# The last two parts of a two-layer transformer: feed-forward from the raw residual, and cross attention of layer 1 in another order

**Profile.** The page is one execution under the profiler, slowest core; times in us unless marked ns, Lnnn a source line. Parts: engine busy times, 40 slices in busy tenths (PEclk is TensorE's granted clock), DMA queues, the critical chain, the costliest instruction groups (busy, mean ns, idle before and its releaser), DMA issues.

```text
span 415.0 us, 7748 instructions; the slowest of 8 cores (413.3 to 415.0 us)
## 1 busy us (share of the span) xinstructions
PE 395.9 (95%) x2858; PEld 289.9 (70%) x2858; DVE 294.7 (71%) x770; ACT 248.0 (60%) x600; POOL 105.3 (25%) x178
## 2 busy tenths in 40 slices
PE   6999999999999999999999899999999999999883
PEld 4965757566666665655668778898898888766662
DVE  3587779777687887876774445878878877793364
ACT  3344577565865667477675364775876966466250
POOL 1432101030010200002920143434545546201213
PEclk9999999999999999999999999999999999999998
DMA  6941000021000000145500300010000023001000
GB/s 176 361 144 52 1 2 2 0 90 28 2 0 2 2 0 2 30 125 171 190 23 2 102 1 27 0 28 0 2 1 2 0 78 108 2 0 32 15 17 26
DMA packets 8342, 19.13 MB, mean 46 GB/s; under 512 B 1970, under 2 KB 3504, under 8 KB 7664
## 3 DMA queue, kind: packets, MB, share of 16 engines
q1 hardware_dynamic: 8304, 18.63, 14.3%
HBM read 17.73 MB, written 0.26 MB: 43 GB/s over the span
## 4 chain that ended last, share of the span: by engine, by line
PE 81%; DVE 9%; ACT 4%; POOL 2%; DMA 1%; issue 1%; SPq 0%; POOLq 0%; DVEq 0%
PE a_ps_s L746 16%; PE a_ps_o L834 16%; PE a_ps_s L812 12%; PE t_ps_w L1429 7%; PE t_ps_a L265 6%; PE t_ps_c L1451 5%; PE a_ps_s L325 2%; PE t_ps_c L1497 2%; PE t_ps_w L1438 2%; DMA a_xt<-in_xt 1%; PE t_ps_h L1477 1%; PE l_ps L2131 1%; ACT a_probs L931 1%; PE t_ps_x L1357 1%; PE a_ps_s L331 1%
## 5 line engine op out<-in xcount | busy, mean ns | idle before, releaser
L931 ACT ACTIVATE a_probs<-a_probs,a_negmax 128x1024 f32<-128x1024 f32 (+7 forms) x128 | 98.2, 768 | 61.5 <-DVE a_negmax L989 60.8
L989 DVE CUSTOM_DVE_ANT_0 a_probs<-a_ps_s,a_hide 128x1024 f32<-128x1024 f32 (+7 forms) x128 | 88.7, 753 | 12.1 <-PE a_ps_s L812 11.9
L834 PE MATMUL a_ps_o<-a_probs,a_v_s 128*32 128x512 f32 (+3 forms) x768 | 70.8, 491 | 0.6 <-DVE a_v_s L1003 0.6
L812 PE MATMUL a_ps_s<-a_qs,a_ks 64*128 64x512 f32 (+3 forms) x576 | 59.4, 351 | 1.0 <-DVE a_negmax L989 0.5
L812 PEld LDWEIGHTS a_ps_s<-a_qs,a_ks 64*128 64x128 f32 x576 | 46.4, 185 | 19.5 <-issue 14.6
L834 PEld LDWEIGHTS a_ps_o<-a_probs,a_v_s 128*32 128x32 f32 x768 | 20.2, 109 | 31.7 <-issue 27.2
L1613 ACT ACTIVATE t_pr<-t_ps_w,t_mx 128x78 f32<-128x78 f32 x128 | 28.8, 378 | 5.8 <-DVE t_mx L1738 5.7
L746 PE MATMUL a_ps_s<-a_x_hi,a_w_hi 128*128 128x512 f32 (+1 forms) x68 | 28.3, 416 | 2.1 <-DVE a_x_lo L608 2.0
L265 PE MATMUL t_ps_a<-k_wc,t_heads 128*128 128x256 f32 x128 | 30.2, 381 | 0.0
L1451 PE MATMUL t_ps_c<-k_vw,t_pt 128*128 128x256 f32 (+1 forms) x120 | 26.9, 379 | 0.0
L746 PE MATMUL a_ps_s<-a_x_lo,a_w_hi 128*128 128x512 f32 (+1 forms) x68 | 26.4, 388 | 0.0
(11 more groups left out here) (243 smaller groups left out, 800.3 us busy)
## 6 DMA issues: line engine op xcount, KB each, us to landing
x_wkv<-in_wkv SPq DMA_DIRECT2D x3, 768.0 KB, 7.9
a_w<-in_a_w SPq DMA_DIRECT2D x8, 256.0 KB, 7.3
x_wkv<-in_w_t SPq DMA_DIRECT2D x2, 1024.0 KB, 11.5
a_xt<-in_xt SPq DMA_DIRECT2D x4, 256.0 KB, 5.9
a_wv<-in_a_wv SPq DMA_DIRECT2D x4, 256.0 KB, 8.1
x_wq_t<-in_wq_t SPq DMA_DIRECT2D x1, 1024.0 KB, 6.3
x_wout<-in_wout SPq DMA_DIRECT2D x1, 1024.0 KB, 9.9
k_wc<-in_wc SPq DMA_DIRECT2D x1, 1024.0 KB, 12.5
```

The lines of the kernel that those rows point to most:

```text
L812: mm = pe.matmul(ps_s[:, h, at:at + hi - lo], ks[rows, m % 2, a, keys], qs[m % 2][rows, b, lo:hi], start=(a, b) == (0, 0), stop=a == 1)
L834: mm = pe.matmul(ps_o[rows, lo:hi], v_s[:, i % 2, k, rows], probs[:, i % 2, c // 2, at:at + hi - lo], start=j == 0, stop=last)
L931: nc.scalar.activation(probs[:, i % 2, h, lo:lo + n], probs[:, i % 2, h, lo:lo + n], ACT.Exp, bias=negmax[:, m % 2, j, h:h + 1], scale=-1. ...
L989: nc.vector.tensor_tensor_reduce(probs[:, i % 2, h, lo:lo + n], ps_s[:, h, lo:lo + n], hide[:, 0:n], -DH ** -0.5, 3.4e38, ALU.add, ALU.min ...
```

**Starting point.**

- time, median of 3 runs (lowest to highest): 419.34 us (418.74 to 419.54)
- the profiled execution: its time / span of its slowest core: 416.8 us / 415.0 us
- spans of the 8 cores in it: 413.3 to 415.0 us
- busy in the span: TensorE, VectorE, ScalarE, GpSimd: 95%, 71%, 60%, 25%
- chain that ended last: TensorE, VectorE, ScalarE, GpSimd: 81%, 9%, 4%, 2%
- granted TensorE clock, mean of the 8 cores: 0.992 to 0.999

**Reference program.**

```python
def _layernorm(x, axis=-1, eps=1e-05):
    m = jnp.mean(x, axis=axis, keepdims=True)
    v = jnp.var(x, axis=axis, keepdims=True)
    return (x - m) / jnp.sqrt(v + eps)
...
    def _L1_xattn_ref(x, context, Wq, Wk, Wv, Wo, bo):
...
        scale = d ** (-0.5)
        q = (x @ Wq).reshape(B, Sq, h, d).transpose(0, 2, 1, 3)
        k = (context @ Wk).reshape(B, -1, h, d).transpose(0, 2, 1, 3)
        v = (context @ Wv).reshape(B, -1, h, d).transpose(0, 2, 1, 3)
        scores = jnp.einsum('bhid,bhjd->bhij', q, k) * scale
        attn = jax.nn.softmax(scores, axis=-1)
        out = jnp.einsum('bhij,bhjd->bhid', attn, v)
        out = out.transpose(0, 2, 1, 3).reshape(B, Sq, h * d)
        return out @ Wo + bo

    def _L1_ffn_ref(hidden_states, W, b, lora_down, lora_up, down_aux, up_aux):
...
        lilora_weight = up_aux @ (lora_up @ (lora_down @ down_aux))
        base = jnp.einsum('bsi,oi->bso', hidden_states, W) + b
        delta = jnp.einsum('bsi,oi->bso', hidden_states, lilora_weight)
        return base + ALPHA * delta
    x = _layernorm(x + _L0_attn_ref(...))
    x = _layernorm(x + _L0_xattn_ref(...))
    x = _layernorm(x + _L0_ffn_ref(...))
    x = _layernorm(x + _L1_attn_ref(...))
    x = _layernorm(x + _L1_xattn_ref(x, ctx_768, ...))
    x = _layernorm(x + _L1_ffn_ref(x, ...))
    return x
```

**Change tried.** The matrix w_ff gets the identity added on its diagonal (VectorE, two blocks of 128 by 128, in unit 7 of the attention stage) and then its column means subtracted: TensorE takes the means as a product with a matrix of 1/256 in turn 1 of token stage 0, VectorE subtracts them from all of w_ff. Multiplied by the residual before its normalisation, this matrix gives the centred residual times w_ff plus the centred residual itself, so that what is left to do is to multiply by the reciprocal deviation and to add the bias row, which VectorE does in one instruction. The normalised x5 and its sum with the bias row (xb5, on GpSimd) are not made any more. In cross attention of layer 1 the first maxima are taken before slot 1's normalisation, both score pieces of slot 0 go ahead of the transposes of slot 1, the sums and scalings are taken apart, and GpSimd scales slot 0's probabilities while VectorE scales slot 1's.

```diff
     def round_identity(self, nc, keep):
         nc.vector.tensor_copy(keep.ident_b[:], keep.ident[:])
+
+    def add_identity(self, nc, dve, keep):
+
+        dve.wait_ge(self.taken, 6)
+        for i in range(DC):
+            nc.vector.tensor_tensor(keep.w_ff[:, i, i * P:(i + 1) * P], keep.w_ff[:, i, i * P:(i + 1) * P], keep.ident[:],
+                                    ALU.add).then_inc(self.taken, 1)
+
+    def average(self, pe, by, ones, bank):
+
+        pe.wait_ge(self.taken, 8)
+        for i in range(DC):
+            mm = pe.matmul(bank, ones, by[:, i, :], start=i == 0, stop=i == DC - 1)
+        mm.then_inc(self.averaged, 1)
+
+    def less_average(self, nc, dve, keep, bank):
+
+        dve.wait_ge(self.averaged, 1)
+        nc.vector.tensor_tensor(keep.w_ff[:], keep.w_ff[:], bank.rearrange("p (a n) -> p a n", a=1).broadcast_to([P, DC, D]),
+                                ALU.subtract).then_inc(self.taken, 1)
+
+    def forward_ready(self, pe):
+        pe.wait_ge(self.taken, 9)
...
                 if i in (4, 5):
                     ffn.sum_weights(nc, dve, i - 4)
+                if i == 7:
+                    ready.add_identity(nc, dve, keep)
...
                 at(turn_hidden, FORWARD)
+                if u == 1:
+                    pe.wait_ge(ones, 3)
+                    start.taken(pe, first + 1)
+                    ready.average(pe, keep.w_ff, mean[:], ps_x[:, 0:D])
                 at(scores, SCORE)
...
                 if u == 1:
+                    ready.forward_ready(pe)
                     start.tensor(pe, first + 5, first + 9)
...
+                if u == 1:
+                    ready.less_average(nc, dve, keep, ps_x[:, 0:D])
                 at(soft_scores, SCORE, 0, 1)
...
                 if u == 1:
                     pool.wait_ge(start.weighed[0], start.weighed[1])
                     nc.gpsimd.memset(x3[:, :, 3:4], 1.0).then_inc(ones, 1)
+                    nc.gpsimd.memset(mean[:], 1.0 / D).then_inc(ones, 1)
...
@@ -2153,7 +2186,7 @@
             def turn_probs(pe, s):
 
                 for i in range(2):
-                    pe.wait_ge(sem["prn"], s * 2 + i + 1)
+                    pe.wait_ge(sem["prn_%d" % s], i + 1)
                     for k, (c, w) in turned_blocks(i):
                         mm = pe.transpose(turned_at(s, i, k)[0:w], pr[:, s, c:c + w], ident[:])
...
@@ -2170,9 +2203,9 @@
             @staticmethod
             def turn_x5(pe, s):
 
-                pe.wait_ge(normed[XN], s + 1)
+                pe.wait_ge(res[XN], s + 1)
                 for e in range(DC):
-                    mm = pe.transpose(ps_t[s][:, e * P:(e + 1) * P], x5[:, s, e * P:(e + 1) * P], ident[:])
+                    mm = pe.transpose(ps_t[s][:, e * P:(e + 1) * P], r[:, XN, s, e * P:(e + 1) * P], ident[:])
                 mm.then_inc(sem["x5t"], 1)
 
...
 
+        def scale_probs(engine, tensor_tensor, s, i):
+
+            _, cols, h = pieces(s)[i]
+            probs, heads = pr[:, s, cols].rearrange("p (h j) -> p h j", j=CTX), slice(h, h + HB)
+            engine.wait_ge(sem["rsum"], s * 2 + i + 1)
+            tensor_tensor(probs, probs, rsm[:, s, heads].rearrange("p (h o) -> p h o", o=1).broadcast_to([P, HB, CTX]),
+                          ALU.mult).then_inc(sem["prn_%d" % s], 1)
...
             @staticmethod
-            def norm_cross(dve, s):
-                norm(dve, XN, s, x5)
-
-            @staticmethod
             def residual_forward(dve, s):
-                residual(dve, s, YN, sem["ff"], ps_f, xb5, sem["xb5"])
+
+                dve.wait_ge(sem["ff"], s + 1)
+                dve.wait_ge(rstd_s[XN], s + 1)
+                nc.vector.scalar_tensor_tensor(r[:, YN, s, :], ps_f[s], rstd[:, XN, s, :], keep.rows[:, 3, :],
+                                               ALU.mult, ALU.add).then_inc(res[YN], 1)
+                norm_stats(dve, YN, s)
 
             @staticmethod
...
 
             @staticmethod
+            def normalise(pool, s, i):
+                scale_probs(pool, nc.gpsimd.tensor_tensor, s, i)
...
@@ -2391,8 +2435,8 @@
         step.weigh_values(pe, 1, 0)
         step.turn_x4(pe, 0)
         step.score(pe, 0, 0)
+        step.score(pe, 0, 1)
         step.turn_x4(pe, 1)
-        step.score(pe, 0, 1)
         step.score(pe, 1, 0)
         step.score(pe, 1, 1)
         fold.taken(pe, fold.N - 1)
@@ -2402,8 +2446,8 @@
         step.turn_probs(pe, 1)
         step.weigh(pe, 1)
         step.turn_x5(pe, 0)
+        step.turn_x5(pe, 1)
         step.feed_forward(pe, 0)
-        step.turn_x5(pe, 1)
         step.feed_forward(pe, 1)
 
     @block.scalar
@@ -2421,8 +2465,8 @@
         step.exponentials(act, 0, 0)
         step.turned_x4(act, 1)
         step.exponentials(act, 0, 1)
+        step.exponentials(act, 1, 0)
         step.turned_probs(act, 0)
-        step.exponentials(act, 1, 0)
         step.exponentials(act, 1, 1)
         step.turned_probs(act, 1)
         step.turned_x5(act, 0)
@@ -2437,31 +2481,35 @@
         step.residual_attention(dve, 0)
         step.norm_attention(dve, 0)
         step.residual_attention(dve, 1)
+        step.soft_scores(dve, 0, 0)
         step.norm_attention(dve, 1)
-        step.soft_scores(dve, 0)
-        step.normalise(dve, 0)
-        step.soft_scores(dve, 1)
-        step.normalise(dve, 1)
+        step.soft_scores(dve, 0, 1)
+        step.soft_sum(dve, 0, 0)
+        step.soft_sum(dve, 0, 1)
+        step.soft_scores(dve, 1, 0)
+        step.soft_scores(dve, 1, 1)
+        step.soft_sum(dve, 1, 0)
+        step.normalise(dve, 1, 0)
+        step.soft_sum(dve, 1, 1)
+        step.normalise(dve, 1, 1)
         step.residual_cross(dve, 0)
-        step.norm_cross(dve, 0)
         step.residual_cross(dve, 1)
-        step.norm_cross(dve, 1)
         step.residual_forward(dve, 0)
+        step.residual_forward(dve, 1)
         step.norm_forward(dve, 0)
-        step.residual_forward(dve, 1)
         step.norm_forward(dve, 1)
 
     @block.gpsimd
     def _(pool):
         step = layer.pool
         step.rstd_of(pool, AN, 0)
+        step.rstd_of(pool, AN, 1)
         step.add_row_attention(pool, 0)
-        step.rstd_of(pool, AN, 1)
         step.add_row_attention(pool, 1)
+        step.normalise(pool, 0, 0)
+        step.normalise(pool, 0, 1)
         step.rstd_of(pool, XN, 0)
-        step.add_row_cross(pool, 0)
         step.rstd_of(pool, XN, 1)
-        step.add_row_cross(pool, 1)
         step.rstd_of(pool, YN, 0)
         step.rstd_of(pool, YN, 1)
 

```

More of the change, by code:

```diff
@@ L421, in __init__ @@
         self.made, self.taken = t.sem("p_made"), t.sem("p_taken")
+        self.averaged = t.sem("p_averaged")
         small = ((self.qkv_t[:], src["qkv1_t"]), (self.wo_a[:], src["wo_a"]),
@@ L1294, in token_stage_0 @@
         early.sb("t0_rest", [P, 4 * D * DC])
+        mean = early.sb("t0_mean", [P, P])
         staged = Room(nc, early.at, start.wk0_lo_place)
@@ L1297, in token_stage_0 @@
         heads = Room(nc, start.top, end)
-        tail.rooms = dict(heads=heads, wc=Room(nc, wc_hi_place, early.at), xb=Room(nc, xb_place, xb_end), pt=Room(nc, pt_place, cn_place))
+        tail.rooms = dict(heads=heads, wc=Room(nc, wc_hi_place, staged.lo), xb=Room(nc, xb_place, xb_end), pt=Room(nc, pt_place, cn_place))
         with ExitStack() as over:
@@ L1994, in __init__ @@
         x4 = rooms["xb"].sb("l_x4", [P, SLOTS, D])
-        x5 = rooms["xb"].sb("l_x5", [P, SLOTS, D])
         xb4 = rooms["xb"].sb("l_xb4", [P, SLOTS, D])
-        xb5 = rooms["xb"].sb("l_xb5", [P, SLOTS, D])
         nt = rooms["xb"].sb("l_nt", [P, SLOTS, DC, P])
@@ L2029, in __init__ @@
         names = ("own_t", "own_out", "proj", "q_out", "scores_a", "max_a", "exp_a", "rsum_a", "turned_a", "pt_a_out", "o_a",
-                 "x4t", "x4t_out", "xb4", "xb5", "scores", "max", "exp", "sum", "rsum", "prn", "turned", "pt_out", "o",
+                 "x4t", "x4t_out", "xb4", "scores", "max", "exp", "sum", "rsum", "prn_0", "prn_1", "turned", "pt_out", "o",
                  "x5t", "x5t_out", "ff", "stored", "stats", "eps")
@@ L2301, in soft_scores, with soft_sum, normalise @@
             @staticmethod
[L2302 to L2307, removed]
-            @staticmethod
[L2310 to L2320, removed]
+            def soft_scores(dve, s, i):
+                part, cols, h = pieces(s)[i]
+                dve.wait_ge(sem["scores"], s * 2 + i + 1)
+                nc.vector.tensor_reduce(mx[:, s, h:h + HB], part.rearrange("p (h j) -> p h j", j=CTX), AX.X, ALU.max,
+                                        negate=True).then_inc(sem["max"], 1)
+            @staticmethod
+            def soft_sum(dve, s, i):
+                _, cols, h = pieces(s)[i]
+                heads = slice(h, h + HB)
+                dve.wait_ge(sem["exp"], s * 2 + i + 1)
+                nc.vector.tensor_reduce(sm[:, s, heads], pr[:, s, cols].rearrange("p (h j) -> p h j", j=CTX), AX.X, ALU.add).then_inc(sem["sum"], 1)
+                dve.wait_ge(sem["sum"], s * 2 + i + 1)
```

(10 more changed lines are left out.)

**Estimate beforehand.** It took the bound to be a chain of dependent steps across four engines in the last 15 us, not one engine. 1.5 + 1.1 - 0.4 = 2.2 us, from 419.34 to 417.1 us, 8 times in 10 between 416.0 and 418.4.

**Outcome.** The kernel now needs 1.2% less time.

The changed kernel takes 414.08 us (median of 4 executions, 413.82 to 414.89), the kernel before 419.36 us beside it (418.74 to 419.54). The ratio is 0.988, with a 95% interval of 0.9862 to 0.9898: 5.3 us less, where 2.2 were forecast.

The account below looks back on a forecast made before the run.

Parts of the forecast that it names:

- the forecast's mechanism: Last 15 us: the engines hand two slots to each other, the end waits for slot 1; a shorter chain saves 2.2 us.
- the feed-forward part: End of the kernel: slot 1's transposes read the raw residual at once and its last residual waits less; 1.5 us gone.
- cross attention: GpSimd scales slot 0 and the maxima come earlier, so slot 1's scaling ends near 401.7 instead of 402.80; 1.1 us gone.
- the price of the prepared matrix: Column mean and subtraction in turn 1's waits cost 0.1 us; adding the identity in the attention stage costs up to 0.3.
- the two products: Feed-forward part on TensorE: after the transposes (0.44 us), slot 0's product, then slot 1's, 1.13 us each.
- slot 1's last residual: End of feed-forward on VectorE: no longer waits 0.18 us behind slot 0's normalisation, but follows slot 0's statistics closely.
- both orders: Feed-forward: TensorE runs transposes before both products (2.7 us, not 4.1); VectorE's last residual precedes slot 0's normalisation (0.18 us wait gone).
- The base of 419.34 us: Whole kernel before the change: the time from which the forecast took its 2.2 us to reach 417.1 us.

**Why the prediction was right in direction and wrong in size.**

The forecast was 417.1 us, 2.2 less than before, with 416.0 as the lower end. The kernel took 414.08. The main cause of the faster time is the shorter chain of dependent steps at the end. From slot 1's attention residual to the last normalisation (the tail) the kernel takes 18.19 us instead of 21.19, and the stretches between the attention stage's first product of probabilities and values and that residual are as long as they were (188.02 and 187.97, 11.34 and 11.34, 156.32 and 156.32 us). That a shorter chain there makes the kernel faster was the forecast's mechanism, and it holds. Two steps failed. Its sum was 0.8 us too small (2.2 for 3.0: 0.2 in the feed-forward part, 0.2 in cross attention, 0.4 for the price of the prepared matrix), and it was taken from a time of the kernel before that did not repeat.

- **The feed-forward part, booked at 1.5 us, gave 1.7.** With this half alone, cross attention in its old order, the tail took 19.50 us instead of 21.19. The mis-sized part is mainly the two products: they were booked at 1.13 us each, one after the other, the length of a lone one, and took 1.89 us as one group, which starts while slot 1's transposes still run. So from slot 1's residual to the end of its product it took 2.22 us, where 2.7 were booked and 4.12 had been. Against that, the steps from that product's end to the last normalisation grew from 2.62 to 2.82 us, where 0.1 less was booked: slot 1's last residual, said to wait no longer, now starts 0.26 us after the product instead of 0.18. That 1.7 came out near 1.5 is in part luck, since the two errors have opposite signs.
- **What made this gain is more than the raw residual.** The forecast put it down to transposes that need no normalisation. With the raw residual and the old order of the steps the tail was 19.57 us: 1.38 us worse than with the new order, and only 0.33 better than with the cross-attention half alone (19.90). Before, that order cost nothing on TensorE, since slot 0's product was done (407.41 us) ahead of the normalisation that slot 1's transposes had to wait for (408.08). Once that wait is gone, slot 0's product stands in their way, and on VectorE slot 0's normalisation stands in the way of slot 1's last residual. The forecast did have both orders in its sum, but booked VectorE's with 0.1 us; undone, it costs 0.44 (3.26 us from the last product's end to the last normalisation instead of 2.82).
- **Cross attention, booked at 1.1 us, gave 1.3.** With this half alone, the feed-forward part as before, the tail took 19.90 us. Slot 1's last scaling of its probabilities comes 1.6 us earlier, not 1.1. But its transposes, whose first piece is scaled at 399.49, now come behind slot 0's product on TensorE and start at 400.90, and from the last scaling to the end of slot 1's product it takes 3.10 us instead of 2.80. The Trainium skill, Perfetto Trace Analysis, section Tensor Engine Instruction (MATMUL, LD_WEIGHTS), says that TensorE can pull weight loads ahead of matmuls in flight, and that the other engines work strictly in order; the trace agrees, since the loads for these transposes start at 400.69, 0.2 us ahead of them, while the transposes themselves, which are matmuls, do not pass the product.
- **GpSimd's scaling of slot 0's probabilities is worth 0.54 us of this**, measured by giving it alone back to VectorE (a tail of 18.73 us instead of 18.19). GpSimd is the slower engine, 0.70 us for 128x308 elements against 0.48, a ratio of 1.46. It still gains, since on VectorE the second scaling holds up slot 1's first maximum, and all that follows, by 0.54 us. The Trainium skill, GPSIMD Engine Reference, section 4.1 (Engine selection), sends elementwise work on a tile to VectorE, with GpSimd about twice as slow for two inputs. The trace agrees in the direction, and the factor is smaller here; which engine is right was settled by who was waiting.
- **The price of preparing the matrix, booked at 0.4 us, is nothing that shows.** The column mean (1.03 us on TensorE) and its subtraction (0.69 us on VectorE) lie in waits, of TensorE and of VectorE, that shrank from 1.07 to 0.20 us and from 1.70 to 1.03. The identity (0.49 us on VectorE) lies in a stage that takes 187.97 us against 188.02.
- **The base of 419.34 us was the step that failed most.** With every term right the forecast would have been 3.0 us less than the base, 416.3 us, still 2.3 too high. So the 5.3 us by which the two first medians differ are 3.0 us of the change and 2.3 that no stretch of the traces holds. In two later sessions the kernel before had medians of 417.5 and 417.1 us, while the changed kernel repeated its 414.1 with 413.8: 3.3 us apart, with a ratio of 0.9915 (0.9887 to 0.9943). The profile before had a hint of it: its own execution had taken 416.8 us. What lengthened the first four executions of the kernel before is open, as there is no trace of them. The later 3.3 us agree with the tail's 3.0 within their interval (2.4 to 4.7).

**What to carry to other kernels.**

Where a chain of small steps sets the end, removing one wait pays in full only if the next instruction in each engine's order can go at once: look at what stands ahead of it, and move that too. A slower engine can be the right place for a step if the faster one is what the next slot waits for. And compare kernels by the stretch that was changed, core by core: here it repeats within 0.03 us on all cores of the changed kernel, while the time of that kernel moves by up to 2.3 us from one execution to another (412.5 to 414.9). For the same reason a forecast should not rest on one small set of executions, above all where the profiled one disagrees with it, as 416.8 us did with 419.3 here.

**What the runs showed of the hardware that was not expected.**

Most of the spread between cores comes from the first 38 us, and part of it goes with TensorE's clock. In the eight traces, 13 of 64 cores have a stretch at a granted clock of 0.50 between 7 and 16 us; their first product of probabilities and values starts at 35.5 us in the median (34.8 to 37.7), that of the others at 34.1 (32.9 to 36.3). In the profiled execution of the feed-forward half alone, two cores in the same stretches (busy time and number of instructions of each engine, PEclk, DMA share, GB/s):

```profile
10.00:15.00 5.00, 5.00 (x20) 4.42 (x19) 1.75 (x3) 1.38 (x2) 1.88 (x2) 0.50 0.94 303
...
10.00:15.00 5.00, 5.00 (x37) 4.61 (x36) 3.92 (x6) 2.35 (x4) 3.82 (x4) 1.00 1.04 352
```

The first is core 1, the late one: at a granted clock of 0.50 (1.2 GHz) it got through 20 matmuls where core 4 at 1.00 (2.4 GHz) did 37. Its TensorE had been busy for 2.36 us of the five before, when core 4's was for 4.49. From 7.0 to 8.4 us it ran no matmul, still at 1.00, where core 4 ran 12, and from 8.4 us on its clock was 0.50. So it was late already when the clock fell; how much of its 4.6 us the clock made, no run separates.

The same happens in the tail. In the first profile of the kernel before, core 0 ran at 0.50 (1.2 GHz) from 408 to 411 us, after 2.35 us of matmuls in the four before, and slot 1's last product took 1.81 us instead of 1.13:

```profile
407.60 1.81 PE L2183 MATMUL l_ps<-k_w_ff,l_n 128*128 128x256 f32 x4 [0.46 <-ACT l_n L2244]
...
408.00:411.00 3.00, 1.41 (x4) 0.60 (x2) 1.44 (x5) 0.00 (x0) 0.84 (x3) 0.50 0.13 44
```

From slot 1's attention residual to the end of that product it took 19.24 us, against 18.56 in the median of the cores. In each of the three traces with the old feed-forward part the clock falls on one core of eight before its last product is done, and that core is 0.7 to 0.9 us longer there (0.5 to 0.8 to the last normalisation); in the five traces with the raw residual none of 40 is. In the second trace of the kernel before this made the slowest core: cores 6 and 4 began their first product of probabilities and values together (35.61 and 35.63 us), and core 6, whose clock fell, had the longer span (415.5 and 414.6). That may be a small part of the gain in the slowest core's time; no experiment isolated it.
